# Attention and expert layer: head pairs taken for both sequences in turn, all half experts at the end, no masked copies of the matrix to invert

**Profile.** One profiled execution on the slowest core, in us unless ns is written; L12 is line 12 of the kernel. 1 busy time (PEld: TensorE's weight loads), 2 busy tenths in 40 slices (PEclk: granted clock), 3 DMA queues, 4 the chain that ended last, 5 costly groups with the idle time before them and its releaser, 6 DMA issues.

```text
span 650.2 us, 18746 instructions; the slowest of 8 cores (645.0 to 650.2 us)
## 1 busy us (share of the span) xinstructions
PE 588.1 (90%) x5913; PEld 474.6 (73%) x5913; DVE 556.6 (86%) x1366; ACT 489.9 (75%) x1485; POOL 447.6 (69%) x664
## 2 busy tenths in 40 slices
PE   0767799999999999999999999898999989998886
PEld 0444567888888878888887788676887877887664
DVE  5657898999999989999999999996999779975576
ACT  1777888989898979898988788774888657775330
POOL 2127887979797969797978689763897657773251
PEclk9968999999999999999999999998999989999999
DMA  7041305050405040303030303012030300110000
GB/s 206 5 102 58 104 9 130 2 110 3 111 2 112 1 111 2 111 3 110 3 111 2 111 3 111 1 53 59 3 112 2 78 2 3 29 50 3 0 2 32
DMA packets 29743, 33.49 MB, mean 52 GB/s; under 512 B 2985, under 2 KB 21810, under 8 KB 29650
## 3 DMA queue, kind: packets, MB, share of 16 engines
q1 hardware_dynamic: 28034, 31.16, 17.9%
q10 hardware_dynamic: 1616, 1.15, 0.6%
HBM read 31.19 MB, written 1.11 MB: 50 GB/s over the span
## 4 chain that ended last, share of the span: by engine, by line
PE 66%; DVE 13%; DMA 6%; POOL 5%; ACT 5%; issue 4%; SPq 0%; ACTq 0%; DVEq 0%; POOLq 0%
PE ps_a L718 10%; PE ps_a L1142 7%; PE ps_b L859 5%; PE cs L1050 4%; PE co L1078 4%; PE ps_a L891 4%; PE cs L1065 3%; PE b L975 3%; PE cs L1034 3%; PE co L1077 3%; PE b L963 3%; PE bu L1012 3%; DMA wqkv<-in_w_qkv 2%; DVE cv L733 2%; PE co L1125 2%
## 5 line engine op out<-in xcount | busy, mean ns | idle before, releaser
L733 DVE SCALAR_TENSOR_TENSOR cv<-ps_a,taps,cv 128x511 f32<-128x511 f32 (+2 forms) x192 | 142.2, 741 | 2.9 <-ACT cv L726 1.6
L924 POOL TENSOR_TENSOR bm<-bat,const 128x256 f16<-128x256 f32 x192 | 129.3, 690 | 0.0
L980 DVE TENSOR_TENSOR tt<-tt,b 128x256 f16<-128x256 f16 x192 | 78.4, 415 | 30.6 <-PE b L975 28.4
L970 ACT ACTIVATE m<-b 128x256 f16<-128x256 f32 x192 | 74.4, 388 | 28.6 <-PE b L963 28.0
L1017 ACT CAST tt<-bu 128x256 f16<-128x256 f32 x192 | 72.6, 378 | 7.7 <-PE bu L1012 7.0
L726 ACT ACTIVATE cv<-ps_a,taps 128x512 f32<-128x512 f32 x64 | 44.0, 687 | 41.0 <-PE ps_a L718 40.6
L1142 PE MATMUL ps_a<-wout,yT 128*128 128x256 f32 x256 | 68.4, 390 | 0.0
L963 PE MATMUL b<-tt,bm 128*128 128x64 f16 x768 | 53.5, 193 | 3.3 <-DVE tt L980 2.9
L975 PE MATMUL b<-m,tt 128*128 128x64 f16 x768 | 51.9, 193 | 4.6 <-ACT m L970 3.6
L1012 PE MATMUL bu<-tt,m 128*128 128x64 f16 x768 | 53.8, 193 | 2.3 <-ACT tt L1017 2.3
L975 PEld LDWEIGHTS b<-m,tt 128*128 128x128 f16 x768 | 39.9, 98 | 20.5 <-ACT m L970 8.4
(11 more groups left out here) (272 smaller groups left out, 1889.0 us busy)
## 6 DMA issues: line engine op xcount, KB each, us to landing
wqkv<-in_w_qkv SPq DMA_DIRECT2D x16, 512.0 KB, 7.9
grow<-g_scratch SPq DMA_DIRECT2D x32, 256.0 KB, 6.1
wgate<-in_w_gate SPq DMA_DIRECT2D x16, 256.0 KB, 4.2
wout<-in_w_out SPq DMA_DIRECT2D x16, 256.0 KB, 4.0
gam<-g_scratch SPq DMA_DIRECT2D x32, 96.0 KB, 2.9
x_in<-in_x SPq DMA_DIRECT2D x4, 256.0 KB, 8.1
out_y<-e_hth SPq DMA_DIRECT2D x4, 256.0 KB, 2.6
const<-in_const ACTq DMA_DIRECT2D x1, 448.0 KB, 10.7
```

What stands on the lines that cost most here:

```text
L733: s.done(dve.scalar_tensor_tensor(y[:, r:], ps[:, 0:T - r], tap[:, j, TAPS - 1 - r:TAPS - r], y[:, r:], ALU.mult, ALU.add), f"a_tap{j}{r}")
L924: s.done(pool.tensor_tensor(half_of(bm[:, l, units(g), :], l, 1), half_of(bt[:, units(g), :], l, 1), half_of(mask[:, l, :].unsqueeze(1).br ...
L970: s.done(act.mul(half_of(m1[:, l, units(g), :], l, 0), half_bank(bank, l), -1.0), f"b_Me{l}{g}")
L980: s.done(dve.tensor_tensor(even, even, half_bank(bank, l), ALU.add), f"b_Ve{l}{g}")
```

**Timings so far.**

| what | value |
|---|---|
| median of 3 runs | 652.32 us |
| the profiled execution | 651.83 us, span of its slowest core 650.2 us |
| TensorE busy | 588.1 us (90%) |
| VectorE busy | 556.6 us (86%) |
| ScalarE busy | 489.9 us (75%) |
| GpSimd busy | 447.6 us (69%) |

**Computes.**

```python
# x: (16, 512, 256); attention with H=16 heads, DK=64, DV=128
h = layernorm(x)
q, k, v = (silu(causal_conv4(h @ w)) for w in (w_q, w_k, w_v))
q, k = l2norm(q), l2norm(k)                  # per head
beta = sigmoid(h @ w_b) * 2
g = -exp(A_log) * softplus(h @ w_a + dt_bias)
for t in range(T):                           # gated delta rule, per head
    S = S * exp(g[t])
    S = S + outer(k[t], (v[t] - k[t] @ S) * beta[t])
    o[t] = (q[t] * DK ** -0.5) @ S
y = o * rsqrt(mean(o * o) + 1e-5) * norm_w * silu(h @ w_g)
x = x + layernorm(y @ w_out)
# experts: 8 of them, 32 wide inside, 2 chosen per token
V = layernorm(x) @ Wv.T + bv
r = V @ Wg.T + bg                            # 8 scores
c = sqrt(sum((Wp V) ** 2)) / sqrt(8)         # 8 scores
s = ln(r) * g_r + b_r + sigmoid(alpha) * (ln(c) * g_c + b_c)
w, chosen = softmax(top2(s))
delta = sum over e of w_e * (silu(V @ W1[e].T + b1[e]) @ W2[e].T + b2[e])
x = x + layernorm(V + delta)
```

**Patch.**

- Iteration i is now head pair i // 2 of sequence i % 2. The weights of a pair are loaded and split once and serve two iterations.
- All four half experts (two per sequence) are issued in the last two slots, each with its own small buffers; those of sequence 1 take their big buffers from attention tiles. `warm` issues no matmuls any more.
- GpSimd's masked copies `bm` of the matrix are gone: the matmul of a level reads the unmasked float16 matrix `bhi` (now double buffered), and VectorE applies the mask, which also holds the even part of the identity, while it moves the product from PSUM (`b_Me`, before on ScalarE). The second product then needs no addition, and ScalarE copies it (`b_Ve`, before an addition on VectorE).
- The order lists are new: of the steady slot, of slots 0, 1 and 2, of the slot before the last and of the last. Both sequences' decays are computed in slot 0, the first weights are loaded ahead of the second sequence, and the two scaling steps and the copies of constants come later.

```diff
-WARM = {'warm0': 9, 'warm1': 2, 'warm2': 10, 'warm3': 3, 'warm4': 5, 'warm5': 10, 'warm6': 3, 'warm7': 3}
-
-BANK_BESIDE = {"y_turn": "bu", "q_mm": "ps_b", "h_mm": "bu", "w_turn": "ps_b", "w_mm": "bu", "o_V": "ps_a0"}
-
-BANK_AFTER = ({"y_turn": "b0", "q_mm": "bu", "h_mm": "b1", "w_turn": "bu", "w_mm": "b0", "o_V": ("b1", "ps_a0")},
-              {"y_turn": "b0", "q_mm": "ps_b", "h_mm": "ps_a1", "w_turn": "ps_b", "w_mm": "b0", "o_V": ("ps_a1", "co")})
-
+WARM = {}
+
+SHARED = {"q_mm": "ps_b", "w_turn": "ps_b"}
+EXPERT_BANKS = ({**SHARED, "y_turn": "b0", "h_mm": "b0", "w_mm": "b0", "o_V": "b1"},
+                {**SHARED, "y_turn": "b0", "h_mm": "b0", "w_mm": "b0", "o_V": "bu"},
+                {**SHARED, "y_turn": "ps_a0", "h_mm": "ps_a0", "w_mm": "ps_a0", "o_V": "ps_a1"},
+                {**SHARED, "y_turn": "ps_a0", "h_mm": "ps_a0", "w_mm": "ps_a0", "o_V": "co"})
...
-FIRST_LAG = {**lags_of(FIRST_ORDER), "s_g0": 1, "s_gl0": 1, "s_g1": 1, "s_gl1": 1}
-SLOT_0_LAG = {**{step: LAG.get(step, 0) for step in SLOT_0_ORDER},
-              **{step: lag for step, lag in LAG.items() if lag and step not in SLOT_0_ORDER}}
-ATTN_LAGS, EXPERT_LAGS = LAG["c_acc0"], max(LAG.values())
-LAST_LAG = {**{step: ATTN_LAGS for step in LAST_ORDER}, **{step: lag for step, lag in LAG.items() if step not in LAST_ORDER}}
+FIRST_LAG = {**lags_of(FIRST_ORDER), "n_m1": 1, "s_g0": 1, "s_gl0": 1, "s_g1": 1, "s_gl1": 1}
+SLOT_0_LAG = {"n_zero": 1, "n_scale": 1, **{step: LAG.get(step, 0) for step in SLOT_0_ORDER},
+              **{step: lag for step, lag in LAG.items() if step not in SLOT_0_ORDER}}
+ATTN_LAGS, EXPERT_LAG = 3, 4
+EXPERTS = [f"{step}{q}" for step in EXPERT_CHAIN + ["o_V"] for q in range(4)]
+
+
+def closing(order):
+    lags = {step: lag or EXPERT_LAG for step, lag in lags_of(order).items()}
+    return {**lags, **{step: lag for step, lag in LAG.items() if step not in lags},
+            **{step: 0 for step in EXPERTS if step not in lags}}
+
+
+DRAIN_LAG, LAST_LAG = closing(DRAIN_ORDER), closing(LAST_ORDER)
+EARLY_LAGS = [SLOT_0_LAG] + [{**lags_of(order), **{step: lag for step, lag in LAG.items() if step not in lags_of(order)}}
+                             for order in (SLOT_1_ORDER, SLOT_2_ORDER)]
...
-        bhi, blo = sb("bhi", [P, NU, P], F16), sb("blo", [P, NU, P], F16)
+        bhi2, blo2 = two("bhi", [P, NU, P], F16), two("blo", [P, NU, P], F16)
...
+        spare = [t[:].rearrange("p a b -> p (a b)") for t in (dec, grow, vch, kq[0])]
+        for q in range(NB * HALVES):
+            def t(name, shape, dt=F32):
+                big = ("xf", "xT", "hth", "hw")
+                if q < HALVES or name not in big:
+                    return sb(f"e{q}_{name}", [P] + shape, dt)
+                k = 4 * (q - HALVES) + big.index(name)
+                return spare[k // 2][:, k % 2 * T:(k % 2 + 1) * T].rearrange("p (a b) -> p a b", a=shape[0])
...
-        def load_qkv(i):
-            s.need(sp, i - 1, "s_q3", "s_ql3")
-            s.loaded(sp.dma_start(wq[:], a["w_qkv"][i % NP]), "wqkv_in")
-
-        def load_gate(i):
-            s.need(sp, i - 1, "s_g1", "s_gl1")
-            s.loaded(sp.dma_start(wg[:], a["w_gate"][i % NP]), "wg_in")
+        last_of = lambda hp: NB * hp + NB - 1
+
+        def load_qkv(hp):
+            s.need(sp, hp - 1, "s_q3", "s_ql3")
+            s.loaded(sp.dma_start(wq[:], a["w_qkv"][hp]), "wqkv_in")
+
+        def load_gate(hp):
+            s.need(sp, hp - 1, "s_g1", "s_gl1")
+            s.loaded(sp.dma_start(wg[:], a["w_gate"][hp]), "wg_in")
 
...
-        def split(i):
-            p = i % 2
...
             pieces = [("q", j, by_tile(wq, j), tile(wqh[p], j), tile(wql[p], j), [f"a_proj{j}"]) for j in range(4)]
             pieces += [("g", j, by_tile(wg, j), tile(wgh[p], j), tile(wgl[p], j), ["b_g0", "b_g1"]) for j in range(2)]
             for kind, j, w, hi, lo, users in pieces:
                 if (yield f"s_{kind}{j}"):
-                    s.need_dma(act, i, "wqkv_in" if kind == "q" else "wg_in")
-                    s.need(act, i - 2, *users)
+                    s.need_dma(act, hp, "wqkv_in" if kind == "q" else "wg_in")
+                    s.need(act, last_of(hp - 2), *users)
                     act.activation(hi, w, ACT.Copy, scale=W_SCALE)
                     s.done(act.activation(w, w, ACT.Copy, scale=W_SCALE), f"s_{kind}{j}")
                 if (yield f"s_{kind}l{j}"):
-                    eng = pool if i else dve
-                    s.need(eng, i, f"s_{kind}{j}")
-                    s.need(eng, i - 2, *users)
+                    eng = pool if hp else dve
...
-                for l in range(NLEV):
-                    if (yield f"b_bm{l}{g}"):
-                        s.need(pool, i - 1, f"b_M{l}{g}")
-                        s.done(pool.tensor_tensor(half_of(bm[:, l, units(g), :], l, 1), half_of(bt[:, units(g), :], l, 1),
-                                                  half_of(mask[:, l, :].unsqueeze(1).broadcast_to([P, 4, P]), l, 1),
-                                                  ALU.mult), f"b_bm{l}{g}")
             def parts(g):
                 if (yield f"b_hi{g}"):
                     s.need(act, i, f"b_diag{g}")
-                    s.need(act, i - 1, f"b_P{g}", f"b_lo{g}")
+                    s.need(act, i - 2, f"b_P{g}", f"b_lo{g}")
                     s.done(act.copy(bhi[:, units(g), :], bt[:, units(g), :]), f"b_hi{g}")
                 if (yield f"b_lo{g}"):
                     s.need(pool, i, f"b_hi{g}")
-                    s.need(pool, i - 1, f"b_P{g}")
...
                     if (yield f"b_M{l}{g}"):
-                        s.need(pe, i, f"b_bm{l}{g}", f"b_Ve{l - 1}{g}" if l else f"b_Tf{g}")
+                        s.need(pe, i, f"b_hi{g}", f"b_Ve{l - 1}{g}" if l else f"b_Tf{g}")
                         for k in range(4):
                             u = 4 * g + k
-                            ins = pe.matmul(half_bank(bank, l)[:, k], bm[:, l, u, :], half_of(tt[:, 0], l, 0)[:, u],
+                            ins = pe.matmul(half_bank(bank, l)[:, k], bhi[:, u, :], half_of(tt[:, 0], l, 0)[:, u],
                                             start=True, stop=True)
                         s.done(ins, f"b_M{l}{g}")
                     if (yield f"b_Me{l}{g}"):
-                        s.need(act, i, f"b_M{l}{g}")
+                        s.need(dve, i, f"b_M{l}{g}")
                         if i == 0 and l == 0:
-                            act.wait_ge(s_set, N_SET)
-                        s.done(act.mul(half_of(m1[:, l, units(g), :], l, 0), half_bank(bank, l), -1.0), f"b_Me{l}{g}")
+                            dve.wait_ge(s_set, N_SET)
+                            dve.wait_ge(s_c16, 16)
+                        s.done(dve.tensor_tensor(half_of(m1[:, l, units(g), :], l, 0), half_bank(bank, l),
+                                                 half_of(mask[:, l, :].unsqueeze(1).broadcast_to([P, 4, P]), l, 0),
+                                                 ALU.mult), f"b_Me{l}{g}")
...
-                        s.need(dve, i, f"b_V{l}{g}")
-                        s.done(dve.tensor_tensor(even, even, half_bank(bank, l), ALU.add), f"b_Ve{l}{g}")
+                        s.need(act, i, f"b_V{l}{g}")
+                        s.done(act.copy(even, half_bank(bank, l)), f"b_Ve{l}{g}")
...
-                        ins = pe.matmul(ps_a[m % 2][:, 0:D], yT[:, h, :], wo[p][:, h, :], start=h == 0, stop=h == 1)
+                        ins = pe.matmul(ps_a[m % 2][:, 0:D], yT[:, h, :], wo[i // NB % 2][:, h, :], start=h == 0, stop=h == 1)
...
-                    tile = acc[:, (i // NP) * CH + m, :]
-                    if i % NP == 0:
+                    tile = acc[:, (i % NB) * CH + m, :]
+                    if i < NB:
...
-            last, e = b * NP + NP - 1, ew[h]
+            last, q = NIT - NB + b, HALVES * b + h
+            e = ew[q]
...
-            if b and (yield f"o_V{h}"):
-                for bank in bank_of["o_V"]:
-                    banks.hold(pe, bank, b, f"o_d{h}")
+            if (yield f"o_V{q}"):
+                for bank in bank_of["o_V"] if apart else [bank_of["o_V"]]:
+                    banks.hold(pe, bank, 0, f"o_d{q}")
                 for m in range(HC):
...
+            if (yield f"o_b{q}"):
+                s.need(pe, 0, f"w_T{q}")
                 pe.wait_ge(s_late, 16 * N_LATE)
-                for m in range(HC if b else 1):
+                for m in range(HC):
                     ins = biases(m)
...
         load_qkv(1)
         load_gam(0)
+        store_decays(1)
         load_gate(1)
         for i in range(1, NIT):
+            hp = i // NB
             load_grow(i)
-            if i + 1 < NIT:
-                load_qkv(i + 1)
+            if i % NB == 0 and hp + 1 < NP:
+                load_qkv(hp + 1)
             load_gam(i)
-            load_out(i - 1)
-            if i + 1 < NIT:
-                load_gate(i + 1)
+            if i % NB:
+                load_out(hp)
+            elif hp + 1 < NP:
```

(127 more changed lines are left out.)

436 lines of the change are left out of this document (217 added, 219 removed).

**Predicted.** It took TensorE as the steady bound, VectorE close behind. It stated 652 - 27 - 3 + 15 - 5 = 622 us, then called 631 us likelier because an estimated 9 us of TensorE work only moves; range 618 to 646 us.

**After the run.** New time over old: 0.9285, so faster.

The kernel after takes 606.39 us, the median of 4 runs (606.14 to 606.68), against 652.34 us before. The ratio is 0.9285 (95% interval 0.9273 to 0.9298), that is 46 us faster and outside the predicted range of 618 to 646 us. The profiled execution spans 604.8 us.

A forecast was written before the change was run, and what follows sets the result against it.

The forecast's parts named there:

- The middle's price: Up to 600 us: experts of the first sequence beside attention lose 27 us, given back by moving them out.
- The end's price: End and drain slot before it: four half experts need 54 us of VectorE, partly fitting idle time; 15 us charged.
- the matmuls that move: Part of the middle's loss is TensorE work that only moves, an estimated 9 us, making 631 us likelier.
- The steady slot: Attention: masked copies, half the weight splits and swapped evictions lie beside the bound; 3 us gained only.
- The start: Start of the kernel: earlier loads and its own order lists gain 5 us.
- The strongest way to the other side: End: VectorE serialises four half experts, 27 us more; clock falls, middle returns only 19; near 658 us; slower 0.09.

**Why the kernel is 46 us faster, and why the prediction of 631 us was wrong.**

**The main cause: two half experts no longer run beside attention, and they are nearly free where they run now.** With the expert layer of sequence 0 taken out of the kernel before, it took 615.6 us in place of 652.8: 37 us. With it taken out of the kernel after, the time was 607.3 us in place of 606.4, and 608.4 with filler matmuls that raised the clock at the end. So the move alone accounts for 37 of the 46 us. The prediction had named this as the largest term and the direction was right.

**The middle's price was mis-sized: 27 us forecast, 38 in the slots and 37 in the run.** The forecast converted missing matmuls of three 40 us stretches to time (214 fewer, 19 us) and guessed 27 for the whole. An expert's float32 matmuls are wide (92 of them took 18.2 us, 198 ns each, where the steady slot has 357 in 31.9 us, 89 ns each), so stretches that hold them count few matmuls for a real load, and the cut at 40 us hid the slots. Cut from one iteration's key transposes to the next, the six affected slots take 228.8 us against 6 x 31.8 = 190.8. From start to next start, the records of these experts' 92 matmuls sum to 18.2 us, where 9 was estimated; their VectorE records sum to 38.7 us, while a steady slot leaves VectorE 31.9 - 30.13 = 1.8 us.

**Both engines are full, in different slots.** With the matmuls of these experts left out, but all their waits kept, the kernel before took 643.0 us; with their VectorE work left out, 639.3. Each removal saves 10 and 14 us of 37, since much remains in the slots: three slots have VectorE full (38.05 of 38.2 us in one), one has TensorE full (35.24 of 35.3), and the two longest have neither full, with waits and a clock of 0.96. The forecast treated this as one loss on TensorE. How the 37 us divide is not shown. The work of ScalarE and GpSimd and the waits stayed in both runs, and without its VectorE work the expert layer still held VectorE for 24.6 us through 78 operations on single elements, the longest 1662 ns.

**The end's price failed as a term, and it is the step that failed most: 15 us were charged, then another 9 for the matmuls that move, and the experts cost nothing that the runs can see.** VectorE is busy 40.4 of the last 45 us; without the moved experts, and with filler matmuls in their place, it is busy 27.6 of the last 47 us, and the kernel ends no earlier (608.4 against 606.4 us). A chain of dependent steps, some 16 us of TensorE and 16 of VectorE in the last 36 us of the chain that ended last, sets the end, and the other half experts fit into its idle time. Both runs without them had a lower clock there (at best 0.96 and 0.88 against 1.00 and 0.95); by an estimate from TensorE's 28.2 busy us and the mean clocks of 0.81 and 0.97 this hides at most 5 us. From the last iteration's transposes to the end the kernel after is indeed 4.5 us longer (98.3 against 93.8 us), but it is as long without the moved experts (99.4 us), so this most likely belongs to the new order of the end and not to their work. Adding the 9 us counted the same work twice: the 15 us were already meant for all that moves.

**The sum was added up wrongly, and this brought it nearer.** Its terms, 652 - 27 - 3 + 15 - 5, make 632 us and not the 622 that it states; with the 9 us on top they make 641. So the forecast of 631 us agrees with its own terms only by luck, and these terms were 26 us off, 35 with the nine. The measured terms are about 38 for the middle, 10 for shorter slots, 2 for the start, and 4.5 lost at the end: 45.4 us between the two profiled executions.

**The steady slot was undervalued: 3 us forecast for the masked copies and splits, about 10 measured for shorter slots.** They went from mostly 31.8 us to 31.1, over twelve slots 5.6 + 4.2 = 9.8 us (4.2 being the 42.2 of the late six less the experts' 38). The argument was that work beside the bound is worth little. With the split work put back into the kernel after it took 609.0 us, 2.6 more. With copies of the masked copies' size put back on GpSimd it took 630.9, 24.5 more, although GpSimd was busy only 24.0 of 33.2 us; VectorE waited 20.8 us for GpSimd's power steps between 160 and 480 us, against 7.3 without the copies. So in this order an engine far from full is not beside the bound. But this is not what the removed copies had cost: the kernel before held as many, twelve a slot, at places chosen for them, in a slot of 31.8 us. How much of the 10 us the mask part gives can't be told: alone, in the old order, it made the kernel slower, 756.5 us and, with one step moved, 705.8. The new order and the halved weight loads came with it, and these were not separated.

**The start was nearly right in kind, small in size:** 5 us forecast, 2.1 measured up to the fourth iteration. The first matmul came at 12.1 and not at 15.5 us, but TensorE then waited 7.9 us for the decays of both sequences, and by the first iteration's key transposes the lead was gone (46.5 against 45.5 us). The three slots behind it gave 3.1 us (86.7 against 89.8 us). No run took the start's changes apart.

The strongest way to the other side, that VectorE would serialise the four half experts at the end and cost 27 us, did not come: it is busy 40.4 of the last 45 us, but most of this fills idle time. Nor did the clock fall without the filler matmuls: it was 1.00 and 0.95 in the last two stretches, as before.

**What to carry to other kernels.**

Where engines take a fixed, repeating order, price side work per slot and engine, not as a sum: what exceeds an engine's slack lengthens that slot, whichever engine it is, and different engines can be full in different slots. Work that has idle time of a dependent chain to go into, as at a kernel's end, can be nearly free; measure it by leaving the work out on both sides of the move. Where an operation is left out but its place in the order is kept, look up in the trace how long the engine is still held there. And add up the terms of a forecast a second time: a slip can bring a number nearer and hide that its terms are off. An engine of half load can still be on the path through where its small steps stand in its queue, and swapping engines between steps without redoing the order can cost more than the change gives.

**What the runs showed of the hardware that was not expected.**

VectorE's expert operations ran slower beside attention than at the end: summed over the records of the expert function's lines, 38.7 us in the middle of the kernel before and 30.3 us at its end for the same 116 operations. The same operation in the kernel before and in the kernel after (min/median/max in ns, first and last start):

```profile
L1186 DVE TENSOR_SCALAR acc<-acc,e_mv x8: 334/346/1607, 348.9 to 622.9; 128x256 f32<-128x256 f32 x8
```

```profile
L1252 DVE TENSOR_SCALAR acc<-acc,e_mv x8: 334/345/348, 543.1 to 572.7; 128x256 f32<-128x256 f32 x8
```

The long operation of the kernel before, in the order of time (start, duration, both in us), and what GpSimd did meanwhile:

```profile
347.85 1.09 POOL L827 TENSOR_SCALAR_AFFINE_SELECT dec<-grow 128x1024 f32<-128x1024 f32 x1
...
348.87 1.87 DVE L1186 TENSOR_SCALAR acc<-acc,e_mv 128x256 f32<-128x256 f32 x2
348.91 0.18 POOL L232 TENSOR_TENSOR still<-still 1x1 f32<-1x1 f32 x1
...
349.05 0.63 POOL L913 TENSOR_SCALAR_AFFINE_SELECT bat<-bat 128x512 f32<-128x512 f32 x1
...
349.66 0.66 POOL L569 TENSOR_TENSOR wqkv_lo<-wqkv,wqkv_hi 128x256 f16<-128x256 f32 x1
...
350.29 0.76 POOL L1190 TENSOR_TENSOR e_rstd<-e_rstd,minus_half 128x2 f32<-128x2 f32 x1
```

VectorE's two operations take 1.87 us where two alone take 0.7. The first is the one of 1607 ns: it starts before GpSimd's operation of 347.85 us has ended and ends at 350.48 us, 0.17 us behind GpSimd's operation that ends at 350.32 us; GpSimd's next one, from 350.29 us, runs beside VectorE's second.

The clearest case is the run in which each VectorE step of these experts was one operation on a single element. Of its 78 such operations, with a median of 141 ns, 17 took from 573 to 1662 ns. Each of the 17 ends 8 to 28 ns behind the end of a GpSimd operation, and in 14 cases that one had started first. One of them, and the GpSimd operation beside it:

```profile
391.23 1.66 DVE L1177 TENSOR_TENSOR hush<-still 1x1 f32<-1x1 f32 x1 [0.30 <-POOL e_rv L1274]
```

```profile
391.06 1.82 POOL L854 TENSOR_TENSOR kqs<-kq,gam 128x768 f32<-128x768 f32 x1
```

The Trainium skill (SBUF — State Buffer, SBUF: two separate sides) says that the two engines share one pair of ports, that it is an exclusive lock, and that it goes to whichever starts first for the whole instruction, where VectorE's operation is in a two-port mode or has two inputs in SBUF (then only against a GpSimd operation that reads SBUF). The one-element operations have two such inputs. The trace agrees with such a lock in these ends. No run took GpSimd's work away to test it, and whether it makes up the 8.4 us by which the two sums differ stays open.

Attention's masking step on VectorE, which reads PSUM and one constant, showed no such effect: 418 ns with GpSimd's added copies in the slots, 416 ns without.

The clock at the end differed with what TensorE did there: 0.88 and 0.76 in two stretches with 66 and 51 matmuls, 0.96 and 0.88 with fillers (100 and 114 matmuls), 1.00 and 0.95 with all four half experts (113 and 92). The number of matmuls alone does not order them: 92, many of them wide float32 ones, stand at 0.95 and 114, more than half of them small float16 fillers, at 0.88.
